# Fewer, later row stores and re-ordered row fetches in the spectral stage of a two-layer Metaformer kernel

## The edit

Before, the twelve stores of a pair were issued bank by bank, four each, then a table load, and then the rows of the previous pair were fetched. Now four stores take all full units of a pair at once, after the last bank is copied; the fetches of the previous pair's rows come first in the iteration. In the last pair the four stores wait for banks 0 and 1 only, the rows of the third bank are stored by ScalarE in the next block, and the last two fetches wait for them apart. The fetches of the last pair but one are issued within the block of `spectral_apply`. The copies from `yp` to `yc` walk in the order of `yc`, so that the writes to SBUF are contiguous and the reads from PSUM step by four elements; before it was the other way round.

```diff
-def store_rows(eng, dram, yc, i, bank, out):
+def store_units(eng, dram, yc, i, out):
     h, n = divmod(i, NS)
-    units, singles = kept_rows(dram, h)
-    u = YB * n + 2 * bank
+    units, _ = kept_rows(dram, h)
+    count = YB if n < NS - 1 else YB - 1
     for f in range(QUAD):
-        if bank < 2:
-            eng.dma_start(units[u:u + 2, f].rearrange("u p e -> p u e"), yc[f:128:QUAD, 2 * bank:2 * bank + 2, f]).then_inc(out, 16)
-        elif n < NS - 1:
-            eng.dma_start(units[u, f], yc[f:128:QUAD, YB - 1, f]).then_inc(out, 16)
-        else:
-            eng.dma_start(singles[f], yc[f:RG * len(SINGLES):QUAD, YB - 1, f]).then_inc(out, 16)
+        eng.dma_start(units[YB * n:YB * n + count, f].rearrange("u p e -> p u e"), yc[f:128:QUAD, 0:count, f]).then_inc(out, 16)
+
+def store_singles(eng, dram, yc, h, out):
+    _, singles = kept_rows(dram, h)
+    for f in range(QUAD):
+        eng.dma_start(singles[f], yc[f:RG * len(SINGLES):QUAD, YB - 1, f]).then_inc(out, 16)
...
             for i in range(PAIRS):
-                sp.wait_ge(y_act, 2 * i + 1)
-                store_rows(sp, dram, yc, i, 0, y_out[0])
+                if i:
+                    sp.wait_ge(y_out, stored(i - 1))
+                    h, n = divmod(i - 1, NS)
+                    for group in DONE_AFTER[n]:
+                        load_rows(sp, dram, ys, h, group, rows_in)
+                if i == NS:
+                    sp.wait_ge(g_made, NS * 2 * NQ)
+                    load_inverse(sp, dram, idft, idft_in)
                 sp.wait_ge(y_dve, i + 1)
-                store_rows(sp, dram, yc, i, 1, y_out[1])
-                sp.wait_ge(y_act, 2 * i + 2)
-                store_rows(sp, dram, yc, i, 2, y_out[2])
+                if i < PAIRS - 1:
+                    sp.wait_ge(y_act, 2 * i + 2)
+                    store_units(sp, dram, yc, i, y_out)
+                    if i == NS - 1:
+                        store_singles(sp, dram, yc, 0, y_out)
+                else:
+                    sp.wait_ge(y_act, 2 * i + 1)
+                    store_units(sp, dram, yc, i, units_out)
                 if i + 2 < PAIRS:
                     n = (i + 2) % NS
                     sp.wait_ge(applied, 2 * i + 2)
                     sp.dma_start(uc[:, i % 2, 0:SPANS[n]], kept_table(dram, n)).then_inc(uc_in[i % 2], 16)
-                if i == NS:
-                    sp.wait_ge(g_made, NS * 2 * NQ)
-                    load_inverse(sp, dram, idft, idft_in)
-                if i:
-                    for bank in range(3):
-                        sp.wait_ge(y_out[bank], stored(i - 1))
-                    load_rows(sp, dram, ys, i - 1, rows_in)
...
             def results(i, bank):
                 if i:
-                    eng.wait_ge(y_out[bank], stored(i - 1))
+                    eng.wait_ge(y_out, stored(i - 1))
...
-                copy(yc[:, 2 * bank:2 * bank + ys_].rearrange("p y f e -> p y e f"),
-                     yp[:, bank, 0:ys_ * QUAD * EH].rearrange("p (y e f) -> p y e f", y=ys_, f=QUAD)).then_inc(y_taken, 1)
+                copy(yc[:, 2 * bank:2 * bank + ys_],
+                     yp[:, bank, 0:ys_ * QUAD * EH].rearrange("p (y e f) -> p y f e", y=ys_, f=QUAD)).then_inc(y_taken, 1)
...
 # inverse_and_conv, SyncE
-            for bank in range(3):
-                sp.wait_ge(y_out[bank], stored(PAIRS - 1))
-            load_rows(sp, dram, ys, PAIRS - 1, rows_in)
+            sp.wait_ge(units_out, 16 * QUAD)
+            load_rows(sp, dram, ys, HALVES - 1, CHUNKS - 1, rows_in)
+            sp.wait_ge(singles_out, 16 * QUAD)
+            load_rows(sp, dram, ys, HALVES - 1, CHUNKS, rows_in)
             load_experts(sp, dram, w1a, w1_in, range(W1_PARTS[0] // W1_STEP))
...
 # inverse_and_conv, ScalarE
+            act.wait_ge(y_act, 2 * PAIRS)
+            store_singles(act, dram, yc, HALVES - 1, singles_out)
             norm.act_squares(act)
```

More of the change, by code:

```diff
@@ L883, in kept_rows, with load_rows @@
             flat[first + many:first + many + few].rearrange("(f p e) -> f p e", f=QUAD, e=EH))
-def store_rows(eng, dram, yc, i, bank, out):
+def store_units(eng, dram, yc, i, out):
     h, n = divmod(i, NS)
-    units, singles = kept_rows(dram, h)
-    u = YB * n + 2 * bank
+    units, _ = kept_rows(dram, h)
+    count = YB if n < NS - 1 else YB - 1
     for f in range(QUAD):
-        if bank < 2:
-            eng.dma_start(units[u:u + 2, f].rearrange("u p e -> p u e"), yc[f:128:QUAD, 2 * bank:2 * bank + 2, f]).then_inc(out, 16)
-        elif n < NS - 1:
-            eng.dma_start(units[u, f], yc[f:128:QUAD, YB - 1, f]).then_inc(out, 16)
-        else:
-            eng.dma_start(singles[f], yc[f:RG * len(SINGLES):QUAD, YB - 1, f]).then_inc(out, 16)
+        eng.dma_start(units[YB * n:YB * n + count, f].rearrange("u p e -> p u e"), yc[f:128:QUAD, 0:count, f]).then_inc(out, 16)
[3 more added lines that the diff above has]
+        eng.dma_start(singles[f], yc[f:RG * len(SINGLES):QUAD, YB - 1, f]).then_inc(out, 16)
 def stored(i):
-    return 16 * QUAD * (i + 1)
-def load_rows(eng, dram, ys, i, rows_in):
-    h, n = divmod(i, NS)
+    return 16 * QUAD * (i + 1 + (i >= NS - 1))
+def load_rows(eng, dram, ys, h, s, rows_in):
     units, singles = kept_rows(dram, h)
     half = slice(h * EH, (h + 1) * EH)
[L910 to L917, removed]
+    if s < CHUNKS:
+        rows = units[4 * s:4 * s + 4].rearrange("u f (g w r) e -> r (u f g) w e", g=GROUPS, r=2)
+    else:
+        rows = singles.rearrange("f (g w r) e -> r (f g) w e", g=len(SINGLES), r=2)
+    count = rows_used(s) // 2
+    for r in range(2):
+        eng.dma_start(ys[r * count:(r + 1) * count, s, :, half], rows[r]).then_inc(rows_in[s], 16)
 IDFT_LOADS = 3 + 2 * len(SINGLES)
@@ L933, in load_inverse, with spectral_apply @@
                           dram["idft"][first + rows:first + rows + QUAD, n]).then_inc(idft_in, 16)
-def spectral_apply(nc, dram, hats, mat, mat_in, tab, tab_out, ys, y_out, idft, rows_in, idft_in, w, bias, w_in,
+def spectral_apply(nc, dram, hats, mat, mat_in, tab, tab_out, ys, yc, y_act, y_out, units_out, idft, rows_in, idft_in, w, bias, w_in,
                    gate, gate_in):
@@ L955, in spectral_apply @@
         uc = tab[:, 0:2 * SMAX // QUAD].rearrange("c (n q) u -> c n q u", n=2)
-        yc = m.at("yc", [128, YB, QUAD, EH], AT_PX)
         gp = m.psum("gp", GB)
         yp = m.psum("yp", 3)
-        g_made, g_act, g_dve, y_made, y_act, y_dve, applied = m.sems("g_made g_act g_dve y_made y_act y_dve applied")
+        g_made, g_act, g_dve, y_made, y_dve, applied = m.sems("g_made g_act g_dve y_made y_dve applied")
         uc_in = m.sems("uc_in0 uc_in1")
@@ L975, in _ @@
             for i in range(PAIRS):
-                sp.wait_ge(y_act, 2 * i + 1)
-                store_rows(sp, dram, yc, i, 0, y_out[0])
-                sp.wait_ge(y_dve, i + 1)
-                store_rows(sp, dram, yc, i, 1, y_out[1])
-                sp.wait_ge(y_act, 2 * i + 2)
-                store_rows(sp, dram, yc, i, 2, y_out[2])
+                if i:
[6 more added lines that the diff above has]
+                    load_inverse(sp, dram, idft, idft_in)
+                sp.wait_ge(y_dve, i + 1)
+                if i < PAIRS - 1:
[3 more added lines that the diff above has]
+                        store_singles(sp, dram, yc, 0, y_out)
+                else:
+                    sp.wait_ge(y_act, 2 * i + 1)
+                    store_units(sp, dram, yc, i, units_out)
                 if i + 2 < PAIRS:
@@ L1103, in load_experts, with inverse_and_conv @@
         eng.dma_start(w1[:, to:to + W1_STEP], dram["w1"][:, of:of + W1_STEP]).then_inc(w1_in[i], 16)
-def inverse_and_conv(nc, dram, const, mask, x, ys, y_out, idft, part, rows_in, idft_in, w, bias, w_in, w1a, w1b, w1_in, w2a, w2_in):
+def inverse_and_conv(nc, dram, const, mask, x, ys, yc, y_act, units_out, idft, part, rows_in, idft_in, w, bias, w_in, w1a, w1b, w1_in, w2a, w2_in):
     with ExitStack() as ctx:
@@ L1119, in inverse_and_conv @@
         acc = inv
-        inv_ok, masked, restored, conv_ok, framed = m.sems("inv_ok masked restored conv_ok framed")
+        inv_ok, masked, restored, conv_ok, framed, singles_out = m.sems("inv_ok masked restored conv_ok framed singles_out")
         block = ctx.enter_context(nc.Block())
@@ L1496, in build @@
         ys = m.at("ys", [128, ROW_SETS, 2 * B, C], AT_Q)
+        yc = m.at("yc", [128, YB, QUAD, EH], AT_PX)
         idft = m.at("idft", [128, ROW_SETS, 2, HALF], AT_R1)
@@ L1509, in build @@
         mat_in = m.sems("mat_in00 mat_in01"), m.sems("mat_in10 mat_in11")
-        y_out = m.sems("y_out0 y_out1 y_out2")
+        y_act, y_out, units_out = m.sems("y_act y_out units_out")
         rows_in = [m.sem(f"rows_in{i}") for i in range(ROW_SETS)]
@@ L1518, in build @@
             spectral_forward(nc, dram, const, gates, mask, tab, tab_out, x, [fps[:, i] for i in range(QUARTERS)])
```

(4 more changed lines are left out.)

## What the kernel has to compute

```python
# x: (16, 128, 28, 28); layer 0
x = x + conv_l1_distance(_ln_c(x), L0_conv_W)
t = _to_tokens(x)                                  # (b, 128 channels as sequence, ...)
t = t + _stu(_ln_t(t), ...)                        # spectral filters, below
# U = irfft(Vf * rfft(u)); out = einsum('btkd,k,kde->bte', U, s, M)   (plus and minus forms)
...
# layer 1
x = x + conv3x3(_ln_c(x), L1_conv_weights) + L1_conv_bias
t = t + experts(_ln_t(t), gate, weight1, weight2)  # 64 experts, top 8 tokens each
```

## Baseline

| what | before |
|---|---|
| median time | 1135.41 us (1134.78 to 1136.05) |
| profiled execution, its time and span | 1132.56 us, 1130.6 us on core 6 |
| spans of the eight cores | 1124.3 to 1130.6 us |
| PE (TensorE) busy | 1073.8 us, 95% |
| DVE (VectorE) busy | 897.4 us, 79% |
| ACT (ScalarE) busy | 869.0 us, 77% |
| period of a pair in `spectral_apply` | about 19.9 us (first stores at 814.91 and 834.82 us) |
| last piece of the chain that ended last, bound by transfers | load of `k_w1a`, 27.79 us from 1091.73 us |
| expert matmuls ahead of it in that chain | 10.54 us from 1081.17 us |

### Profiler output for the unedited kernel

How to read it: one execution, slowest core, us unless ns; L and a number is a source line. 1 busy time by engine, 2 the same in 40 slices (tenths; PEclk the granted TensorE clock), 3 DMA queues, 4 the chain that set the end, 5 groups by cost and what they waited for, 6 DMA issues and landing times. The chain is left out here.

```text
span 1130.0 us, 27976 instructions; the slowest of 8 cores (1124.3 to 1130.6 us)
## 1 busy us (share of the span) xinstructions
PE 1073.8 (95%) x12601; PEld 602.7 (53%) x12601; DVE 897.4 (79%) x1077; ACT 869.0 (77%) x805; POOL 9.4 (1%) x112
## 2 busy tenths in 40 slices
PE   7998989999999999999999999979899999969897
PEld 4554546554554554545564545545566666635552
DVE  6999999999999999999999999934676666603211
ACT  5999999999999999999999999922566666600120
POOL 2000000000000000000000000000000000000010
PEclk8999999999999999999999999999999999989999
DMA  6000001400002200000300000742932134149967
GB/s 174 2 24 23 2 1 40 90 2 2 2 1 44 62 2 2 2 1 18 87 2 1 2 2 2 158 135 83 221 87 84 51 96 134 52 119 325 352 205 252
DMA packets 35630, 83.15 MB, mean 74 GB/s; under 512 B 17364, under 2 KB 21814, under 8 KB 33494
## 3 DMA queue, kind: packets, MB, share of 16 engines
q1 hardware_dynamic: 35224, 80.97, 25.2%
q10 hardware_dynamic: 288, 0.40, 0.1%
HBM read 70.68 MB, written 10.67 MB: 72 GB/s over the span
## 5 line engine op out<-in xcount | busy, mean ns | idle before, releaser
L716 PE MATMUL a_acc<-a_diff,a_selectors 128*32 128x378 f32 (+3 forms) x8704 | 695.6, 479 | 17.3 <-ACT a_diff L487 10.5
L487 ACT ACTIVATE a_diff<-s_fp,a_neg 128x1512 f32<-128x1512 f32 (+2 forms) x388 | 550.4, 2426 | 4.1 <-PE a_acc L716 4.0
L716 PEld LDWEIGHTS a_acc<-a_diff,a_selectors 128*32 128x32 f32 x8704 | 372.6, 110 | 338.2 <-issue 201.4
L622 DVE TENSOR_SCALAR a_diff<-a_z,a_w 128x1458 f32<-128x1458 f32 (+2 forms) x532 | 493.6, 991 | 9.0 <-PE a_acc L716 8.0
L1065 DVE COPY bm_gf<-bm_gp 128x480 f32<-128x480 f32 (+3 forms) x220 | 125.2, 612 | 64.6 <-PE bm_gp L1006 63.6
L1092 ACT ACTIVATE bm_gf<-bm_gp 128x480 f32<-128x480 f32 (+1 forms) x220 | 112.5, 565 | 79.9 <-PE bm_gp L1006 79.8
L487 ACT ACTIVATE a_diff<-a_z,a_neg 128x1512 f32<-128x1512 f32 (+2 forms) x104 | 150.5, 1536 | 6.0 <-DVE a_z L303 4.2
L634 DVE SCALAR_TENSOR_TENSOR a_diff<-a_z,a_w,a_diff 128x1512 f32<-128x1512 f32 x64 | 114.5, 1789 | 0.7
L1033 PE MATMUL bm_yp<-bm_gf,k_tab 128*32 128x256 f32 x1568 | 107.2, 387 | 1.8 <-issue 1.8
L1006 PEld LDWEIGHTS bm_gp<-k_hats,k_mat 128*128 128x128 bf16 x1280 | 85.2, 98 | 43.0 <-DVE bm_gf L1065 21.8
L1006 PE MATMUL bm_gp<-k_hats,k_mat 128*128 128x160 bf16 (+1 forms) x1280 | 105.5, 233 | 1.7 <-PEq L734 1.5
(11 more groups left out here) (217 smaller groups left out, 386.3 us busy)
## 6 DMA issues: line engine op xcount, KB each, us to landing
k_w1a<-in_w SPq DMA_DIRECT2D x10, 2048.0 KB, 21.0
a_cand<-in_mat SPq DMA_DIRECT2D x4, 2048.0 KB, 16.9
k_mat<-scratch_mat_parts SPq DMA_DIRECT2D x32, 256.0 KB, 11.4
k_tab<-scratch_utab SPq DMA_DIRECT2D x6, 960.0 KB, 5.5
k_w1b<-in_w SPq DMA_DIRECT2D x2, 2048.0 KB, 47.2
k_w2a<-in_w SPq DMA_DIRECT2D x2, 2048.0 KB, 42.5
scratch_utab<-k_tab SPq DMA_DIRECT2D x4, 960.0 KB, 9.6
scratch_mat_parts<-a_mpart SPq DMA_DIRECT2D x4, 768.0 KB, 5.7
```

The lines of the kernel that those rows point to most:

```text
L487: act.activation(placed(n, g, t), image(t, source), ACT.Relu, bias=neg[:, t.j, t.tap, g:g + 1]).then_inc(act_tile, 1)
L622: dve.tensor_scalar(placed(n, g, t), image(t), scalar, None, ALU.max).then_inc(dve_tile, 1)
L716: mm = pe.matmul(to, selectors[:, t.j * PER_GROUP:(t.j + 1) * PER_GROUP], at, start=(n == 0), stop=(n == STEPS - 1), skip_group_check=True)
```

## A guess before measuring

TensorE was taken to set the pace in the pairs, and SyncE's late arrival at the block's end to delay the inverse. An earlier start, 6.0 us, plus clock, 1.3, gave 7.3: 1135.4 - 7.3 = 1128.1 us, range 1125.0 to 1131.5.

## On the chip

New time over old: 0.9943, so faster.

The kernel after takes 1128.11 us (median), the kernel before beside it 1133.57 us: ratio 0.9943, 95% interval 0.9928 to 0.9958, which is 6.5 us less, give or take 1.7. In some executions of either kernel (one of ten before, three of eleven after) the cores of a die show a lower granted clock and the time is 1188 us or more: the medians in this document count them, the ratios and their intervals leave them out, and without them the means are 1133.66 and 1127.17 us. The profiled execution of the kernel after has a span of 1123.1 us on core 4 (1130.6 us on core 6 before); the medians of the two dies' spans fell from 1128.2 and 1129.2 us to 1121.2 and 1121.3 us.

What follows compares the result with a forecast made beforehand.

Steps and rivals of the forecast that it cites:

- the ten pairs keep their pace: Inside the ten pairs TensorE sets the pace, so the period of a pair stays at 19.9 us.
- What could have gone the other way: Copies stepping through PSUM take twice their 2.8 us per pair, delaying matrix copies 1 us in each pair: 1138 us.
- TensorE starts the inverse 6.0 us earlier: At the block's end SyncE finishes issuing by 993.4 us, so TensorE starts near 994.3 instead of 1000.36 us.
- the last two sets of rows come in time: In the inverse, they land near 1000 and 1003 us, needed about 13 us after its start: no new wait.
- the end moves along: Later stages hang on TensorE up to the experts, transfers idle before those, so the bound of expert weights moves along.
- the clock term: At the inverse's start, a pause under 4 us brings back 1.3 of about 1.6 us lost to half speed.

Runs made afterwards that it cites:

- the four kernels that were profiled on one chip: Kernel before with only the fetches moved, 0.9980; kernel after with fetches put back last, 0.9976, copies in old order, 0.9945, or ten small matmuls in the pause, 0.9924.

## Review

### Why the prediction was mostly right, and which step failed

The forecast was 1128.1 us, 7.3 us less than before, and 6.5 us less was measured (interval 4.8 to 8.2).

The main cause is that SyncE reaches the end of the spectral block earlier. TensorE cannot begin the inverse transform until every engine has left that block, and SyncE was last, with twelve stores and four fetches of about 0.6 us each to issue one after another. TensorE's pause there fell from 9.48 to 9.82 us before to 3.23 to 3.41 us after. On cores where it had been 9.82 us it was 7.19 us with the fetches moved and nothing else (time 0.20% down), and 6.01 us with the merged stores and new copies alone (0.24% down); the two parts, 2.63 and 3.81 us, add up to 6.44, and the whole change took off 6.41.

Point by point:

- That the ten pairs keep their pace was right: idle before the matrix matmuls was 1.7 us in all before and 1.8 us after, and from the first stores of the first pair to those of the ninth it is 158.2 us before and 158.4 us after, 19.8 us a pair. What could have gone the other way, copies that step through PSUM and so take twice as long, did not come: a wide copy took 0.60 to 0.69 us instead of 1.04 to 1.12. With the copies put back in their old order only the pause changed, by 0.35 us, so the quicker copies were hidden in the pairs too.
- That TensorE starts the inverse 6.0 us earlier was right in mechanism and 0.4 us small: the pause shrank by 6.41 us. The forecast kept the old length of the last VectorE copy, 1.04 us, and it became 0.69 us.
- That the last two sets of rows come in time was right: the inverse ran without a wait, in 20.03 us on each of the three cores that kept the full clock.
- That the end moves along was right: from the end of the last apply to the start of the load that ends the chain the eight cores took 101.7 us on the mean before and 94.4 us after, 7.2 us less. On the slowest core that load began 8.4 us earlier, 1.5 us of which lie ahead of the pause, where the two cores compared had ended their last apply at different times.
- The step that failed is the size of the clock term. The forecast said that with a pause under 4 us most of the 1.6 us lost to half speed at the start of the inverse would come back, and put 1.3 us into the sum. The 1.6 us were read on one core; against the 20.03 us of an inverse at full clock the loss was 1.5 us there and 2.2 us on the mean of the eight. A pause of 3.2 to 3.4 us is not short enough to rely on: three cores of eight kept the full clock, five read 0.50 to 0.63 over the first 4 us of the inverse. On two of the five the clock fell only when the inverse had run for about 1 us. The mean over the cores came down by 0.8 us (inverse 22.2 to 21.4 us), but the time is that of the slowest core, and there the inverse took 21.73 us after against 21.55 before. On the slowest core of the profiled executions the term was worth nothing.

That the measured median of the kernel after, 1128.11 us, meets the forecast to the hundredth is luck: the kernel before measured 1133.57 us beside it and not the 1135.41 us that the forecast started from, and the gain was smaller than forecast.

That the slow start comes from TensorE's idleness in the pause was tested: ten small matmuls between the last apply and the inverse left that distance as it was, 3.2 to 3.4 us, and kept TensorE busy for 2.5 us of it. All eight cores then began at a granted clock of 1.00 and the inverse took 20.0 us on each, where beside it the kernel after took 21.4 us on the mean. The ratio to the kernel before went from 0.9946 to 0.9931, about 1.7 us; as the intervals overlap, the traces carry this reading and the time does not. The Trainium skill, "TensorE: Matmul & The Clock Gate", section "What's actually happening", has a gate that gives the array half its clock after idleness and the full clock when it is busy; the windows here agree, 0.50 on the worst cores and 1.00 with the pause filled.

What is left open is how the gain of 6.5 us divides exactly. The pause gives 6.3 us on the mean of the cores (9.65 - 3.32) and the clock 0.8 us on the mean, 7.1 together, within the interval of what was measured. The last load of expert weights took 26.3 us on the mean before and 26.7 us after, which would give back some of it, but with one profiled execution of each kernel and cores between 25.4 and 28.2 us this is not shown.

### What to carry to other kernels

At the end of a block look for the engine that comes last, and count what it still issues after the last result: each transfer cost 0.6 us of issue here, and sixteen of them in a row kept every engine from the next block, though that block needed the rows they carry only some 9 us after its start or later (an estimate: three of seven equally long sets of rows come first, of 20.0 us in all). Take from that list what could have gone earlier, merge the rest, and hand what is left to an engine that is free in the next block. When the pause is shortened but not closed, look at the clock of what follows on every core, not on one, and where it is still low try throwaway matmuls in the pause: here they gave every core its full clock back, though the time alone doesn't show the gain.

### What the runs showed of the hardware

- Pauses of the same length, 3.2 to 3.4 us, were followed by the full clock on some cores and by half of it on others of the same execution; after 3.6 to 3.8 us (copies in the old order) one core of eight stayed at 1.00, and after 5.8 us and more none did. On some cores the clock fell only when the inverse had run for about 1 us: on the slowest core 0.93 in its first microsecond, then 0.50 for three.
- Copying 512 columns from PSUM to SBUF cost by the side that steps: with the writes to SBUF 256 bytes apart 1.12 us on ScalarE and 1.04 us on VectorE, with the reads from PSUM 16 bytes apart and the writes in order 0.60 and 0.69 us. The copies of 480 columns with both sides in order take 0.57 us on ScalarE, so the stepping read costs it next to nothing.
- A store of five units, 40 KB, takes SyncE as long to issue as one of 8 or 16 KB: about 0.61 us against 0.59 to 0.60.
- A third level of the clock, 0.81, showed in the four kernels that were profiled on one chip, and in no other profile here. With the clock held over the pause it came on all eight cores between 1003 and 1006 us, late in the inverse, and stayed for 4 to 14 us; then three cores went on at 0.50, though TensorE had no pause, and four were back at 1.00 within the inverse. On one core it began while that core's DMA share was 0.06 or less, so the core's own loads did not set it off. The Trainium skill, "TensorE: Matmul & The Clock Gate", section "Seeing it yourself", tells of a current limiter that takes a whole die to 13/16 of the clock, which is 0.81. That number agrees; that it takes the whole die does not: with the copies in the old order cores 6 and 7 were at 0.81 from 1006 to 1015 us, while cores 4 and 5 of the same die stayed at 1.00 with TensorE as busy. No run here shows what set the level off or explains the 0.50 behind it.
